# Gating lora_B as the stationary operand, folds in one step, and an earlier completion of two layer-2 tiles

## What was changed

The gating of lora_B takes lora_B itself as the stationary operand and the gate matrix `g8` (64 columns) as the moving one, so that its result has the rank on the partitions, and the transposes go. GpSimd copies a quarter of `bl_nat` at a time into `bl_c`, ordered for it; the columns of `up_w` are thus permuted, and the up projections read them in runs of 32 elements. All folds are in tile 17 (T1 - 3), the gating too, and the splitting of the layer-2 weight begins earlier in the queues of ScalarE and VectorE. `add_rows2` of tiles 20 and 21 stands ahead of the next transpose in VectorE's queue.

```diff
-        bl_nat = place("bl_nat", [P, NLORA, OPB, RANK], F32, S0 + 16 * KB)
+        bl_nat = place("bl_nat", [P, P, RANK], F32, S0 + 16 * KB)
+        bl_c = [place(f"bl_c{i}", [P, R8, 4, RANK], F32, S0 + (8 + 4 * i) * KB) for i in range(2)]
+        bq_hi = place("bq_hi", [P, NB * R8, FOURS], F32R, S0)          # FOURS = P // 4
+        bq_lo = place("bq_lo", [P, NB * R8, FOURS], F32R, X0 + 2 * KB)
...
 # SyncE: the gated rows go out in tile T1 - 3 instead of T1 - 2, 8 stores as before; hop(T1) no longer among them
+                    for z, (done, src) in enumerate(((bqhi_ok, bq_hi), (bqlo_ok, bq_lo))):
+                        sp.wait_ge(done, UPS)                           # UPS = FOURS // R8 = 4
+                        for j in range(4):
+                            sp.dma_start(up_d[z, :, :, 2 * P * j:2 * P * (j + 1)].rearrange("b r o -> r b o"),
+                                         src[RANK * j:RANK * (j + 1), :, :].bitcast(F32).rearrange("r (b e) g -> r b (e g)", b=NB))\
+                              .then_inc(up_out[z], 16)
...
 # GpSimd
-            for c in range(OPB):
-                G.tensor_copy(bl_c[c][:, :, :], bl_nat[:, :, c, :]).then_inc(blc_ok, 1)
+            for c in range(UPS):
+                if c >= 2:
+                    pool.wait_ge(bg_ps, c - 1)
+                G.tensor_copy(bl_c[c % 2][:, :, :, :],
+                              bl_nat[:, :, :].rearrange("p (j g) r -> p g j r", j=4)[:, R8 * c:R8 * (c + 1), :, :]).then_inc(blc_ok, 1)
...
 # ScalarE, tile T1 - 3: b_out(0..7) gone, up_hi(0..3) there; tile T1 - 2: weight_hi(0..3) without up_hi between
 # VectorE, tile T1 - 3
                     lo_tile1(g + 1)
+                    up_lo(0)
+                    up_lo(1)
+                    up_lo(2)
                     dve.wait_ge(w2_in, 64)
-                    for j in range(5):
+                    split_fold(0)
+                    up_lo(3)
+                    for j in range(1, KC):
                         split_fold(j)
 # VectorE, tile T1 - 2
+                    refine(g - 1)
                     newton(T1)
                     newton(g)
+                    weight_lo(0)
+                    weight_lo(1)
                     lo_tile1(g + 1)
+                    weight_lo(2)
+                    weight_lo(3)
                     transposed(T1)
 # VectorE, layer 2
                 if g + 1 < TILES:
                     lo_tile2(g + 1)
+                if T1 < g < T1 + 3:
+                    add_rows2(g - 1)
                 if g < T1 + 2:
                     newton(g + 3)
                 if T1 < g and g + 2 < TILES:
                     transposed(g + 2)
...
-                if g > T1:
+                if g > T1 + 2:
                     add_rows2(g - 1)
 # TensorE
-            def b_transposes(c):
...
             def b_gating(n):
...
-                mm(side[n % 2][0:NB * R8, :], g8[:, :, :].rearrange("p b r -> p (b r)"),
-                   b_tr[:, :, k, half * P // 2:(half + 1) * P // 2, :].rearrange("p z o c -> p o z c"), start=True, stop=True).then_inc(bg_ps, 1)
+                for i in range(R8):
+                    ins = mm(side[n % 2][:, :].rearrange("p (x g) -> p x g", g=R8)[:, :, i],
+                             bl_c[n % 2][:, i, :, :].rearrange("p c r -> p (c r)"),
+                             g8[:, :, :].rearrange("p b r -> p (b r)"), start=True, stop=True)
+                ins.then_inc(bg_ps, 1)
...
                     elif g == T1 - 3:
-                        b_transposes(k)
                         if k == 0:
                             tile_transposes(g + 1)
-                        if k >= 3:
-                            fold(k - 3)
+                        if k < UPS:
+                            b_gating(k)
+                        for j in {2: (0,), 3: (1,), 4: (2,), 5: (3,), 6: (4, 5), 7: (6, 7)}.get(k, ()):
+                            fold(j)
                     elif g == T1 - 2:
-                        if k < 3:
-                            fold(5 + k)
...
-                        if k % 2:
-                            b_gating(k - 1)
-                            b_gating(k)
...
+                    moved = up_w[0:KX, batch_of(n), :].rearrange("k (j e g) -> k e j g", j=4, e=R8)
...
-                        ins = mm(dst, AXT[n % 2][:, :], up_w[0:KX, bt, o:o + w], start=fresh, stop=n == last)
+                        ins = mm(dst, AXT[n % 2][:, :], moved[:, o // P:(o + w) // P, :, :], start=fresh, stop=n == last)
```

More of the change, by code:

```diff
@@ L68, in build_fusion_layer @@
     OPB = D // P
+    FOURS = P // 4
     taps = nc.dram_tensor("taps", [H, CH, D], F32, kind="Internal").ap()
@@ L72, in build_fusion_layer @@
     mid_x = nc.dram_tensor("mid_x", [H, CH, D], F32, kind="Internal").ap()
-    up_d = nc.dram_tensor("up_d", [2, NB * R8, NQR, D], F32, kind="Internal").ap()
+    up_d = nc.dram_tensor("up_d", [2, NB, RANK, D], F32, kind="Internal").ap()
     bias_d = nc.dram_tensor("bias_d", [2, D], F32, kind="Internal").ap()
@@ L140, in build_fusion_layer @@
         a_nat = place("a_nat", [P, NQR, D], F32, S0)
-        bl_nat = place("bl_nat", [P, NLORA, OPB, RANK], F32, S0 + 16 * KB)
[L142 to L147, removed]
+        bl_nat = place("bl_nat", [P, P, RANK], F32, S0 + 16 * KB)
+        bl_c = [place(f"bl_c{i}", [P, R8, 4, RANK], F32, S0 + (8 + 4 * i) * KB) for i in range(2)]
+        bq_hi = place("bq_hi", [P, NB * R8, FOURS], F32R, S0)
+        bq_lo = place("bq_lo", [P, NB * R8, FOURS], F32R, X0 + 2 * KB)
         as_st = place("as_st", [P, KC, P], F32R, S0 + 32 * KB)
@@ L235, in build_fusion_layer @@
         ag_ps, ag_ev = sem("ag_ps"), sem("ag_ev")
-        bt_ps, bt_ev = sem("bt_ps"), sem("bt_ev")
         bg_ps, bqhi_ok, bqlo_ok = sem("bg_ps"), sem("bqhi_ok"), sem("bqlo_ok")
@@ L260, in build_fusion_layer @@
         NEARLY = 4
+        UPS = FOURS // R8
         def unit(kind, i):
@@ L359, in hop @@
                 sp.wait_ge(d_ok, t - T1 + 1)
-                if t == T1 + 1:
-                    sp.wait_ge(up_out[0], 64)
                 if t >= T1 + 2:
@@ L372, in up_load @@
                     sp.dma_start(up_w[row:row + RANK, batches, :].bitcast(F32),
-                                 up_d[z, 2 * R8 * s:2 * R8 * (s + 1)].rearrange("(b r) q o -> (r q) b o", b=2)).then_inc(up_in[s], 16)
+                                 up_d[z, batches].rearrange("b r o -> r b o")).then_inc(up_in[s], 16)
                 sp.dma_start(up_w[3 * RANK:KX, batches, :].bitcast(F32),
@@ L442, in _ @@
                     sp.wait_ge(l_ok, NQ)
-                    sp.dma_start(bias_r[96:97, :], bias.rearrange("(o n) -> o n", o=1)).then_inc(bias_in, 16)
+                    sp.dma_start(bias_r[96:97, :].rearrange("o (j e g) -> o j e g", j=4, e=R8),
+                                 bias.rearrange("(o e j g) -> o j e g", o=1, e=R8, j=4),
+                                 allow_slow_non_contiguous=True).then_inc(bias_in, 16)
                 for q in TAPS.get(g, ()):
@@ L450, in _ @@
                     sp.dma_start(bias_d[1:2, :], bias_r[96:97, :]).then_inc(bi_out, 16)
-                if g == T1 - 2:
[L452 to L457, removed]
+                    for z, (done, src) in enumerate(((bqhi_ok, bq_hi), (bqlo_ok, bq_lo))):
[4 more added lines that the diff above has]
+                              .then_inc(up_out[z], 16)
+                if g == T1 - 2:
+                    hop(T1)
                 if g == T1 - 1:
@@ L499, in _ @@
             G = nc.gpsimd
+            own_b = lora_B.rearrange("n (e d) r -> (n e) d r", e=R8)
             n_own = [0]
@@ L622, in _ @@
                     pool.wait_ge(wave_ok, NM)
-                    pool.dma_start(bl_nat[:, 0:NLORA - 1, :, :],
-                                   lora_B[0:NLORA - 1].rearrange("n (p c) r -> p n c r", c=OPB)).then_inc(lb_in, 16)
+                    pool.dma_start(bl_nat[:, 0:P - R8, :], own_b[:, 0:P - R8, :]).then_inc(lb_in, 16)
             pool.wait_ge(r_ok, NQ)
@@ L628, in _ @@
             pool.dma_start(a_nat[:, :, :], lora_A.rearrange("n (r q) i -> (n r) q i", q=NQR)).then_inc(la_in, 16)
-            pool.dma_start(bl_nat[:, NLORA - 1, :, :], lora_B[NLORA - 1].rearrange("(p c) r -> p c r", c=OPB)).then_inc(lb_in, 16)
+            pool.dma_start(bl_nat[:, P - R8:P, :], own_b[:, P - R8:P, :]).then_inc(lb_in, 16)
             pool.wait_ge(bs_in, 16)
@@ L642, in _ @@
             pool.wait_ge(lb_in, 32)
-            for c in range(OPB):
[L644 to L648, removed]
-                G.tensor_copy(bl_c[c][:, :, :], bl_nat[:, :, c, :]).then_inc(blc_ok, 1)
+            pool.wait_ge(aperm_ok, NQR - 1)
+            for c in range(UPS):
[3 more added lines that the diff above has]
+                              bl_nat[:, :, :].rearrange("p (j g) r -> p g j r", j=4)[:, R8 * c:R8 * (c + 1), :, :]).then_inc(blc_ok, 1)
             pool.wait_ge(gemm_ok, T1)
@@ L844, in down_out @@
                 ins.then_inc(ag_ev, 1)
[L846 to L851, removed]
-            def up_hi(n):
```

(58 more changed lines are left out.)

## The computation

```python
h = concatenate([s4d_kernel(log_dt, x, B, inv_A_real, A_imag, 1024), txt], axis=1)
h = h + layernorm(h) @ (attn_w * block_mask).T                      # layer 1
y = layernorm(h)                                                    # layer 2
A_eff = einsum('bn,nri->bri', gate, lora_A)                         # 8 x 32 x 1024
B_eff = einsum('bn,nor->bor', gate, lora_B)                         # 8 x 1024 x 32
delta = (y @ A_eff.T) @ B_eff.T + (y @ lora_A_shared.T) @ lora_B_shared.T
h = h + y @ kernel + bias + delta
```

## The kernel as it stood

| | |
|---|---|
| time, median of 3 runs | 579.94 us (579.74 to 580.39) |
| profiled execution, its time and span | 579.29 us, span 577.5 us |
| busy TensorE / VectorE / ScalarE / GpSimd | 558.9 / 390.8 / 302.4 / 83.4 us |
| chain that ended last | TensorE 83%, VectorE 8%, ScalarE 4%, DMA 3% |
| waits of TensorE from 248 to 356 us | 3.4 us on `h_t` (line 1343), 0.7 us on `w_raw` (line 841), 0.6 us on `w_raw` (line 1200) |
| granted TensorE clock, 347.5 to 361 us | 0.87 (1.00 in the stretches around it) |
| GpSimd's copies of `bl_nat` | 8 of 128x512, 740 ns each |

### Its profile

How to read it: one execution, slowest core, us unless ns; L and a number is a source line. 1 busy time by engine, 2 the same in 40 slices (tenths; PEclk the granted TensorE clock), 3 DMA queues, 4 the chain that set the end, 5 groups by cost and what they waited for, 6 DMA issues and landing times.

```text
span 577.5 us, 8481 instructions
## 1 busy us (share of the span) xinstructions
PE 558.9 (97%) x3270; PEld 489.5 (85%) x3270; DVE 390.8 (68%) x615; ACT 302.4 (52%) x512; POOL 83.4 (14%) x143
## 2 busy tenths in 40 slices
PE   3999999999999999999999997999999999999998
PEld 2899788888888888888856896999999999999997
DVE  7987999999589999462568945554554544655422
ACT  3986367459336833374578963433454434444110
POOL 5883121211111132123000000000000000000000
PEclk9999999999999999999999998999999999999999
DMA  8941043333432378859227796645443355432311
GB/s 312 358 142 74 26 139 128 109 111 109 147 110 73 110 228 230 278 188 326 100 73 158 213 214 165 157 138 132 160 129 111 109 141 156 142 109 74 91 55 74
DMA packets 51141, 85.17 MB, mean 147 GB/s; under 512 B 5163, under 2 KB 36267, under 8 KB 50974
## 3 DMA queue, kind: packets, MB, share of 16 engines
q1 hardware_dynamic: 50414, 80.44, 46.0%
q0 software_dynamic: 688, 4.19, 2.3%
HBM read 42.67 MB, written 31.47 MB: 128 GB/s over the span
## 4 chain that ended last, share of the span: by engine, by line
PE 83%; DVE 8%; ACT 4%; DMA 3%; SPq 1%; issue 1%; ACTq 0%; DVEq 0%
PE acc L1437 20%; PE acc L1439 20%; PE acc L1438 20%; PE side L1462 5%; PE tp L1437 3%; PE tp L1438 3%; PE tp L1439 3%; PE tp L1414 3%; DMA q_t<-d_t 1%; DVE w_lo L1228 1%; DMA w_nat<-in_L_attn_weight_dram 1%; DVE dT L1039 1%; PE side L1546 1%; PE acc L1669 1%; PE side L1569 1%
## 5 line engine op out<-in xcount | busy, mean ns | idle before, releaser
L1437 PE MATMUL acc<-w_hi,d_hi 128*128 128x512 f32 (+3 forms) x672 | 248.8, 370 | 5.0 <-DVE h_t L1343 3.4
L1439 PE MATMUL acc<-w_hi,d_lo 128*128 128x512 f32 (+3 forms) x672 | 241.8, 360 | 0.0
L1438 PE MATMUL acc<-w_lo,d_hi 128*128 128x512 f32 (+3 forms) x672 | 241.3, 359 | 0.0
L1437 PEld LDWEIGHTS acc<-w_hi,d_hi 128*128 128x128 f32 x672 | 126.9, 189 | 19.6 <-issue 6.8
L1439 PEld LDWEIGHTS acc<-w_hi,d_lo 128*128 128x128 f32 x672 | 126.8, 189 | 19.0
L1438 PEld LDWEIGHTS acc<-w_lo,d_hi 128*128 128x128 f32 x672 | 127.0, 189 | 10.0
L612 POOL TENSOR_TENSOR ltmp<-c_im,lead 128x1024 f32<-128x1024 f32 x15 | 31.5, 2100 | 146.8 <-DVE left L1143 105.7
L778 ACT ACTIVATE kst<-side 128x512 f32<-128x512 f32 x32 | 18.9, 598 | 55.8 <-PE side L1462 55.7
L1039 DVE STREAM_TRANSPOSE dT<-q_t 128x1024 f32<-128x1024 f32 x20 | 45.4, 2271 | 3.8 <-DMA q_t<-d_t 3.2
L1439 PE MATMUL tp<-w_hi,d_lo 128*128 128x256 f32 x160 | 45.1, 282 | 0.0
L1437 PE MATMUL tp<-w_hi,d_hi 128*128 128x256 f32 x160 | 45.1, 282 | 0.0
(11 more groups left out here) (200 smaller groups left out, 852.8 us busy)
## 6 DMA issues: line engine op xcount, KB each, us to landing
q_t<-d_t SPq DMA_DIRECT2D x80, 128.0 KB, 3.3
out_dram<-h_t SPq DMA_DIRECT2D x19, 512.0 KB, 3.8
taps<-kst SPq DMA_DIRECT2D x16, 512.0 KB, 4.1
h_t<-taps SPq DMA_DIRECT2D x16, 512.0 KB, 3.4
mid_x<-h_t SPq DMA_DIRECT2D x16, 512.0 KB, 4.1
h_t<-mid_x SPq DMA_DIRECT2D x16, 512.0 KB, 4.8
m_nat<-in_L_attn_mask_dram SPq DMA_DIRECT2D x8, 512.0 KB, 7.5
w_nat<-in_L_attn_weight_dram SPq DMA_DIRECT2D x8, 512.0 KB, 6.5
```

What stands on the lines that cost most here:

```text
L1437: mm(dst, l_hi, r_hi, start=start, stop=False)
L1438: mm(dst, l_hi, r_lo, start=False, stop=False)
L1439: return mm(dst, l_lo, r_hi, start=False, stop=stop)
```

## On the chip

New time over old: 0.9848, so faster.

| | before | after |
|---|---|---|
| time, median | 579.84 us (4 runs, 579.24 to 580.39) | 571.02 us (4 runs, 570.44 to 571.66) |
| ratio, 95% interval | | 0.9848 (0.9831 to 0.9865) |
| profiled execution, its time and span | 579.29 us, 577.5 us | 570.80 us, 569.0 us |
| busy TensorE / VectorE / ScalarE | 558.9 / 390.8 / 302.4 us | 554.2 / 387.9 / 292.0 us |

The kernel is faster by 8.8 us (1.5%); the forecast was 571.1 us. Lines of the kernel after are not those of before: the gating of lora_A is line 1534 there, that of lora_B 1547, the folds 1560, the turns of the rows 1630, the up projections 1646.

What follows compares the result with a forecast made beforehand. TensorE, busy nearly throughout, was taken to bound the stretch, as long as VectorE keeps up. Gating and folds, earlier completion and up projections summed to 579.9 - 4 - 5.3 + 0.5 = 571.1 us, range 567.0 to 574.5.

Steps and rivals of the forecast that it cites:

- The gating and the folds: Late layer 1 on TensorE: new gating of lora_B saves 4.5 us; with fold waits and small gaps, net about 4 us.
- a wait of 1 us for each of two pairs of folds: Folds standing back to back: each pair waits about 1 us, an estimate, for VectorE to empty the two banks.
- A step: Gating of lora_B: eight products, 128x128 stationary operand, 64 columns; 1.68 us each, 6.7 us for all four.
- The earlier completion: First layer-2 tile completed before the next transpose: TensorE's 3.37 us stand and lower clock go, 5.3 us gained.
- the reason given: For the 5.3 us at layer 2's start: the addition's inputs are there before the transpose's DMA lands.
- The up projections: The 24 up projections, 11.3 us in all, read runs of 32 elements: no more than 0.5 us lost.
- The strongest way to the other side: Broken runs make the up projections 2.0 times as long, 11.3 us, giving 582 us; chance of slower 0.05.
- GpSimd's copies: Copies by GpSimd, like the stores of the gated rows, claimed to be off the path.

## Looking back

### Why the prediction was right, and where its reason was not

The forecast was 571.1 us and 571.02 us came out. The main cause of the gain of 8.8 us is that a stall of TensorE ahead of tile 22, the third tile of layer 2, went (5.1 us, of which 3.4 us idle time and the rest a lower clock behind it: 0.62 and 0.52 of full speed from 351 to 353 and to 355 us). Next to it TensorE has less work in the last tiles of layer 1 (3.2 us): over them its busy time falls by 4.1 us (51.29 to 47.23) and its idle time grows by 0.9 us (0.64 to 1.49). That the sum came out to 0.1 us is in part luck: the prediction expected 0.8 us too much gain from the work in layer 1 and 0.2 us too much from the stall, set 0.4 us too much against it for the up projections, and left out the 0.4 us by which the last tiles of layer 1 start earlier.

**The gating and the folds, forecast at 4 us.** The mechanism held; the term was mis-sized by 0.8 us. The prediction let the transposes of lora_B and its eight gating products go for four steps of gating, and added a wait of 1 us for each of two pairs of folds (the products that put the shared low-rank term into the layer-2 weight). A step was forecast at 1.68 us from the same form in lora_A's gating and measured at 1.73 us. From the start of tile 17 (the third last of layer 1) to that of tile 20 (the first of layer 2) it is 51.93 us before and 48.72 us after. What was too small was the price of having all folds in one tile: two folds back to back take 2.1 us against 0.93 us of work, so that a pair waits 1.2 us, and another fold, which stands alone, waits as well, 1.2 us for 0.47 us. That is 3.1 us of waits where the prediction, without a row for them, took 2 us. With the folds spread again, one to a chunk, the stretch took 47.67 us and the kernel 570.09 us, even though a new wait of 0.94 us for the split of the next tile came up.

**The earlier completion, forecast at 5.3 us.** The size was right but for 0.2 us, by which a start in the timeline and one in the chain had been subtracted from one another (18.22 us from turn to turn, not 18.4). The attribution was not: the prediction gave these 5 us to the new place of the additions in VectorE's queue, and that place adds nothing that the trace shows to the rest of the change. With the additions put back and all else kept, the kernel took 571.84 us, with no stall ahead of tile 22 and an even clock, and from the start of tile 17 to the last product 295.65 us against 295.69; the 0.8 us between the medians lie ahead of that. With the new place alone, in the kernel before, it took 574.88 us, 4.6 us less than the kernel before beside it, and the stall was gone: there the reason given, that the additions' inputs come before the transpose's, holds. Each of the two halves cures the same stall; together they cure it once. The step that failed was to assume that what keeps TensorE idle in the kernel before would still be late after the rest of the change.

**What the rest of the change did to the stall.** In the kernel before, the additions that free tile 22's accumulator stood in VectorE's queue behind the statistics of tile 24 and the transpose of tile 23, whose rows had to land first; both came late. After the change VectorE comes to layer 2 about 3 us earlier against TensorE. ScalarE no longer copies the transposed lora_B (busy 31.96 instead of 39.24 us from tile 17 to 20), and the split of the layer-2 weight begins earlier; which of these gives the lead was not tried apart. VectorE starts the transpose of tile 21 at 327.61 us before, 5.1 us after TensorE starts tile 20 (322.50 us); after, at 321.03 us, 2.1 us after it (318.92 us). Timeline of VectorE, before:

```profile
327.61 2.25 DVE L1039 STREAM_TRANSPOSE dT<-q_t 128x1024 f32<-128x1024 f32 x1
```

After:

```profile
321.03 2.30 DVE L1026 STREAM_TRANSPOSE dT<-q_t 128x1024 f32<-128x1024 f32 x1
```

Counted from the start of tile 20, and with the additions in their old place so that the order is the same, the statistics of tile 24 are there 2.2 us earlier and the rows of tile 23 3.8 us earlier than in the kernel before; the loads that these rows queue behind have been issued 2.2 us ahead of them instead of 0.1 us. Taking the lead away tells that this is the cause: 3 us of arithmetic on VectorE that nothing waits for, with the additions in their old place, put the transpose of tile 21 back to 5.2 us after tile 20 and the rows of tile 23 to 0.1 us behind the loads, and brought a stall of 2.45 us back and the time to 575.19 us; the same arithmetic with the additions in their new place gave 572.09 us and no such stall. So the new order is worth 3.1 us when VectorE is late, 4.6 us in the kernel before, and nothing that the trace shows as the change stands: without it the additions end 0.3 us before tile 22 is due. That makes it a margin, not a gain.

**The late DMA was about half of the stall.** Issuing tile 23's rows ahead of the loads of the gated rows, in the kernel before, cut their landing from 7.8 us at most to 4.0 us and the time to 576.69 us; in the traced execution 1.9 of the 3.4 us of idle time stayed, behind the statistics. That execution is the slowest of its five (578.28 us); how long the others stood isn't known, so that the half is read from the idle time and not from the medians. The Trainium skill says in "DMA: Bandwidth & Descriptors", section "Queues, rings and completion order", that each DMA engine consumes the descriptors of a ring in order. The trace agrees: the same 128 KB transfers, issued by SyncE as the loads are, landed 3.6 us after their issue instead of 6.6 us (medians of four) when only their place in the queue was changed.

**The up projections, forecast at no more than 0.5 us against.** From the turn of the rows in tile 22 to the last product it takes 218.77 us before (355.68 to 574.45) and 218.90 us after (346.99 to 565.89): reading in runs of 128 bytes costs about 0.1 us over the 22 up projections there, 0.24 us for 512 columns where it was 0.23. The strongest way to the other side, twice the time, did not come. GpSimd's copies, 1.0 us each, were off the path as forecast.

### What to carry to other kernels

When two parts of a change remove the same wait, their gains do not add; before either is called the cause, take each one out of the changed kernel or put it alone into the kernel before. A wait in the trace names the instruction that ended last, and behind it stands a whole chain: ask what else would be late by almost as much, since putting right the last link alone (here the DMA) gives back only the distance to the next one. Work taken from an engine off the critical path, or moved ahead in its queue, is worth looking at for the lead that it gives at the next stage, where the bottleneck may come to wait for that engine.

### What the runs showed of the hardware

A product with a 128x128 f32 stationary operand and 64 columns costs 0.216 us (1.73 us for eight), with two records, when its result is written with a stride of 32 bytes; in lora_A's gating, with 16 bytes, it is 0.21 us (0.84 us for four).

Whether the clock fell varied from run to run of one kernel. In the kernel before with tile 23's rows issued first, the profiled run stood 1.86 us, then had a granted clock of 0.50 from 351 to 353 us, showed a mean of 0.997 and took 578.28 us; the four other runs showed 0.999 to 1.00 and took 576.35 to 576.70 us. These have no trace, so how long they stood isn't known, but the lower of TensorE's two clocks (1.2 instead of 2.4 GHz) hardly came up in them, and they took 1.6 to 1.9 us less. The kernel before shows it too: of seven runs, six had a mean clock of 0.996 to 0.997 and took 578.97 to 579.91 us, one had 1.000 and took 577.85 us. It is no rule: with 3 us of arithmetic on VectorE and the late additions, a run at 0.997 took 575.24 us and one at 1.000 took 575.15 us.
